# Six distance slots, evenly split direct stores, norms through PSUM, and unread products on TensorE

**Profile.** How to read it: one execution, slowest core, us unless ns; L and a number is a source line. 1 busy time by engine, 2 the same in 40 slices (tenths; PEclk the granted TensorE clock), 3 DMA queues, 4 the chain that set the end, 5 groups by cost and what they waited for, 6 DMA issues and landing times.

```text
span 859.4 us, 18395 instructions
## 1 busy us (share of the span) xinstructions
PE 668.5 (78%) x5073; PEld 550.0 (64%) x5074; DVE 634.7 (74%) x1880; ACT 429.4 (50%) x929; POOL 278.8 (32%) x429
## 2 busy tenths in 40 slices
PE   4877765008884577850699999999999999999993
PEld 3655554003331266740599998998988898999983
DVE  5899975599998869993467777777777777777762
ACT  2776754766876535430344444444444444444440
POOL 4465553356530005777002222222222221222211
PEclk9999987559998777665699999999999999999997
DMA  4556785631040073786201111111111111111000
GB/s 159 182 170 181 185 183 55 188 126 16 15 124 23 0 223 105 232 267 203 85 27 32 51 51 49 49 49 49 44 38 41 47 48 50 51 51 51 30 10 1
DMA packets 74262, 76.08 MB, mean 89 GB/s; under 512 B 25896, under 2 KB 67821, under 8 KB 73966
## 3 DMA queue, kind: packets, MB, share of 16 engines
q1 hardware_dynamic: 64374, 49.74, 21.2%
q0 software_dynamic: 6944, 17.01, 5.7%
q10 hardware_dynamic: 2880, 8.55, 3.2%
HBM read 52.16 MB, written 23.22 MB: 88 GB/s over the span
## 4 chain that ended last, share of the span: by engine, by line
PE 53%; DVE 22%; POOL 10%; issue 6%; DMA 6%; SPq 1%; ACT 1%; DVEq 0%; POOLq 0%; ACTq 0%
PE bank L1318 8%; PE bank L1319 8%; PE bank L1320 8%; PE bank L1337 8%; PE bank L1336 8%; PE bank L1335 8%; POOL sorted_rows L524 7%; DVE work L952 4%; DVE work L876 3%; DMA w_mem<-in_x 3%; POOL work L507 2%; PE bank L1302 2%; DVE w_mem L808 2%; DMA work<-w_mem 2%; DVE w_mem L741 1%
## 5 line engine op out<-in xcount | busy, mean ns | idle before, releaser
L721 ACT ACTIVATE work<-bank,b_s,relu_scale 128x256 f32<-128x256 f32 x312 | 159.3, 561 | 202.6 <-PE bank L1320 198.1
L533 POOL DMA_INDIRECT out<-work x78 | 86.2, 1105 | 355.9 <-DVE work L1158 335.3
L1318 PE MATMUL bank<-work,w_mem 128*128 128x256 f16 x624 | 171.1, 274 | 1.0 <-DVE work L1131 1.0
L1319 PE MATMUL bank<-work,w_mem 128*128 128x256 f16 x624 | 171.1, 274 | 0.0
L1320 PE MATMUL bank<-work,w_mem 128*128 128x256 f16 x624 | 171.1, 274 | 0.0
L1337 PE MATMUL bank<-w_mem 128*128 x624 | 170.1, 273 | 0.0
L1335 PE MATMUL bank<-w_mem 128*128 x624 | 170.1, 273 | 0.0
L1336 PE MATMUL bank<-w_mem 128*128 x624 | 170.1, 273 | 0.0
L1141 DVE CAST w_mem<-work 128x512 f16<-128x512 f32 x156 | 66.3, 425 | 117.3 <-ACT work L721 115.9
L1143 DVE TENSOR_TENSOR w_mem<-work,w_mem 128x512 f16<-128x512 f32 x156 | 108.0, 692 | 5.4
L1236 PE MATMUL bank<-w_mem,diag 128*128 128x512 f32 x128 | 69.4, 624 | 21.4 <-ACT w_mem L622 10.5
(11 more groups left out here) (215 smaller groups left out, 1240.8 us busy)
## 6 DMA issues: line engine op xcount, KB each, us to landing
work<-sorted_rows SPq DMA_DIRECT2D x39, 260.0 KB, 2.6
w_mem<-in_x SPq DMA_DIRECT2D x32, 256.0 KB, 3.2
w_mem<-in_L_ffn_W ACTq DMA_DIRECT2D x8, 1024.0 KB, 7.3
w_mem<-in_L_ffn_W SPq DMA_DIRECT2D x8, 1024.0 KB, 9.7
work<-in_x SPq DMA_DIRECT2D x6, 1024.0 KB, 6.6
w_mem<-in_ctx SPq DMA_DIRECT2D x32, 77.0 KB
b_all<-in_ctx SPq DMA_DIRECT2D x8, 308.0 KB
sorted_rows<-pad_rows SPq DMA_DIRECT2D x9, 260.0 KB, 3.2
```

The lines of the kernel that those rows point to most:

```text
L533: gp.indirect_dma_start(out_rows, bass.IndirectOffsetOnAxis(ap=tile_in[:, q, t, C_ID:C_ID + 1].bitcast(I32), axis=0), y_o[:, q % OUTS, t, ...
L721: last = sc.activation(h_f[:, j, (c % 2) * TR:(c % 2 + 1) * TR], bank[1 + j][:, (c % 2) * TR:(c % 2 + 1) * TR], ACT.Relu, bias=b1_s[:, bas ...
L1318: te.matmul(to, hi, x_hi[:, u, d, :], start=(d == 0), stop=False)
L1319: te.matmul(to, hi, x_lo[:, u, d, :], start=False, stop=False)
```

**Starting point.**

| what | us |
|---|---|
| median of 3 runs | 861.62 (861.01 to 864.06) |
| the profiled execution, its time / its span | 861.18 / 859.4 |
| TensorE, VectorE, ScalarE, GpSimd busy | 668.5, 634.7, 429.4, 278.8 |
| VectorE busy from 40 to 60 us | 19.83 of 20 |
| L767 and L780 at 133.11 and 134.98 us, GpSimd idle | 0.15 and 0.17 |
| share of the DMA engines, 60 to 80 / 100 to 120 us | 0.59 / 0.99 |
| issues of direct stores, queue of SyncE | 137.37 to 155.52, 16 of them |
| issues of direct stores, queue of ScalarE | 144.05 to 155.64, 8 of them |
| first operation after the last direct store landed | 160.08, VectorE L852 |
| first products of the moves, L1264 | 304.98 |
| first to last indirect scatter, L524 | 327.54 to 408.69 |
| first transposes / first products of the experts | 414.68 / 418.22 |

**Task.**

```python
def _align_one(small, large):                    # small: 77x256, large: 256x256
    D = _pairwise_euclidean(small, large)        # sqrt(max(aa + bb - 2 ab, 0))
    R = _dtw_cost(D)                             # r = d + min(up, left, diagonal)
    i_idx, j_idx, valid = _backtrack(R, T_small, T_large)
    contrib = small[i_idx] * valid[:, None]
    return zeros((T_large, d)).at[j_idx].add(contrib)

x = x + vmap(_align_one)(ctx_1024, _layernorm(x))
xt = _layernorm(x).reshape(-1, 256)
idx, gates = argmax, max of softmax(xt @ Wr + br)
xn = layernorm(xt) * ln_g + ln_b
h = relu(xn @ W1[idx] + b1[idx])
y = (h @ W2[idx] + b2[idx]) * gates
x = x + y
```

**Change tried.** The distances get 6 slots (`b % SLOTS`) instead of 4. For each of the last 6 batches the queue of SyncE issues two of the four direct stores and the queue of ScalarE the other two; before, the first two of these batches went through SyncE's queue whole. The reciprocal deviations `rstd`, the result `turned` of the last Newton step and its square `turned_2` live in PSUM bank 7; a copy brings the result to `rstd_2` in SBUF. Bank 6 alone takes what banks 6 and 7 held. TensorE computes products that nothing reads: 12 ahead of the path's transposes, 8 behind them, and 50 ahead of the experts.

```diff
-SHARED = 28
 DIRECT = GROUPS[-1][1]
+SHARED = DIRECT
+SLOTS = 6
...
-        dist = area(4, SEG, SW + 1, parts=T)
+        dist = area(SLOTS, SEG, SW + 1, parts=T)
...
-        rstd = area(AR, AT)
         rstd_2 = area(B, AT)
         newton = area(AR, AT)
+        rstd, turned, turned_2 = (bank[7][:, n * AR * AT:(n + 1) * AR * AT].rearrange("p (b t) -> p b t", b=AR) for n in range(3))
...
             def finish_dist(i, q):
                 b, r = i * AR + q, q % 4
-                after(pool, sig[f"dist_stored{r}"], 16 * i)
+                after(pool, sig[f"dist_stored{b % SLOTS}"], 16 * (b // SLOTS))
...
-                sc.activation(c_logits[0:T, bass.ds(b, 1), :].rearrange("p b e -> p (b e)"), bank[6 + u][0:T, 0:E], ACT.Copy)\
+                sc.activation(c_logits[0:T, bass.ds(b, 1), :].rearrange("p b e -> p (b e)"), bank[6][0:T, u * E:(u + 1) * E], ACT.Copy)\
...
-                ve.scalar_tensor_tensor(out=rstd_2[:, i * AR + q, :], in0=newton[:, q, :], scalar=-3.0, in1=rstd[:, q, :], op0=ALU.add, op1=ALU.mult)\
-                    .then_inc(sig["rstd_ready"], 1)
+                ve.scalar_tensor_tensor(out=turned[:, q, :], in0=newton[:, q, :], scalar=-3.0, in1=rstd[:, q, :], op0=ALU.add, op1=ALU.mult)\
+                    .then_inc(sig["turned_ready"], 1)
+
+            def keep_rstd(i, q):
+                dve.wait_ge(sig["turned_ready"], i * AR + q + 1)
+                ve.tensor_copy(rstd_2[:, i * AR + q, :], turned[:, q, :]).then_inc(sig["rstd_ready"], 1)
 
             def norm_square(i, q):
                 b = i * AR + q
-                after(dve, sig["dist_done"], b - 3)
-                dve.wait_ge(sig["rstd_ready"], b + 1)
-                ve.tensor_tensor(xx[:, q, :], rstd_2[:, b, :], rstd_2[:, b, :], ALU.mult).then_inc(sig["xx_squared"], 1)
+                dve.wait_ge(sig["rstd_ready"], b + 1)
+                ve.tensor_tensor(turned_2[:, q, :], turned[:, q, :], rstd_2[:, b, :], ALU.mult).then_inc(sig["xx_squared"], 1)
+
+            def norm(i, q):
+
+                b = i * AR + q
+                after(dve, sig["dist_done"], b - 3)
                 dve.wait_ge(sig["xx_squared"], b + 1)
-                ve.tensor_scalar(xx[:, q, :], xx[:, q, :], -0.25 * D * EPS, float(D), ALU.mult, ALU.add).then_inc(sig["xx_ready"], 1)
+                ve.tensor_scalar(xx[:, q, :], turned_2[:, q, :], -0.25 * D * EPS, float(D), ALU.mult, ALU.add).then_inc(sig["xx_ready"], 1)
...
             def products(i, q):
                 b, u = i * AR + q, q % 2
                 after(pe, sig["d2_ready"], b - 1)
-                after(pe, sig["c_logits_kept"], b - 1)
...
+                after(pe, sig["c_logits_kept"], b)
                 for c in range(KD):
-                    last = te.matmul(bank[6 + u][0:T, 0:E], c_t[:, u, c, 0:T], c_t[:, u, c, W0:TW], start=(c == 0), stop=(c == KD - 1))
+                    last = te.matmul(bank[6][0:T, u * E:(u + 1) * E], c_t[:, u, c, 0:T], c_t[:, u, c, W0:TW], start=(c == 0), stop=(c == KD - 1))
...
+            def keep_busy(to, count):
+
+                for _ in range(count):
+                    te.matmul(to[:, :], ones_h[:, :], ones_h[:, :].unsqueeze(1).to_broadcast([P, 4, P]), start=True, stop=True)
+
+            pe.wait_ge(sig["block_kept"], NCH * SEG - 3)
+            keep_busy(bank[0], 12)
             pe.wait_ge(sig["path_done"], 1)
...
+            keep_busy(bank[0], 8)
             pe.wait_ge(sig["path_read"], 1)
...
             pe.wait_ge(sig["table_ready"], 1)
             pe.wait_ge(sig["lo_kept"], 2 * E * CHUNKS)
+            pe.wait_ge(sig[f"scattered{(NG - 2) % SETS}"], GT * 16 * len(range((NG - 2) % SETS, NG, SETS)))
+            keep_busy(bank[6], 50)
```

More of the change, by code:

```diff
@@ L286, in store_direct @@
             eng.dma_start(cost[32 * QUAD[k] + b:32 * QUAD[k] + b + 1, 1 + LAG * k:1 + LAG * k + T, 1:SW + 1],
-                          dist[0:T, q, k, 1:SW + 1]).then_inc(sig[f"direct_stored{q}"], 16)
+                          dist[0:T, b % SLOTS, k, 1:SW + 1]).then_inc(sig[f"direct_stored{b % SLOTS}"], 16)
         def places(n):
@@ L327, in store_dist @@
                 if b < DIRECT:
-                    sp.dma_start(dist_dram[b:b + 1, :, :, :].rearrange("b k t j -> t (b k) j"), dist[:, q, :, :]).then_inc(sig[f"dist_stored{q}"], 16)
+                    sp.dma_start(dist_dram[b:b + 1, :, :, :].rearrange("b k t j -> t (b k) j"), dist[:, b % SLOTS, :, :]).then_inc(sig[f"dist_stored{b % SLOTS}"], 16)
                 else:
@@ L343, in load_cost @@
                 if k == 0:
-                    for r in range(AR):
-                        sp.wait_ge(sig[f"dist_stored{r}"], 16 * len(range(r, last, AR)))
+                    for r in range(SLOTS):
+                        sp.wait_ge(sig[f"dist_stored{r}"], 16 * len(range(r, last, SLOTS)))
                 sp.dma_start(cost[32 * QUAD[k] + first:32 * QUAD[k] + last, 1 + LAG * k:1 + LAG * k + T, :].rearrange("p t j -> p (t j)"),
@@ L361, in _ @@
             sp.wait_ge(sig["x_logits_done"], B)
-            for u in range(AR):
-                sp.wait_ge(sig[f"direct_stored{u}"], 16 * SEG * len([b for b in range(DIRECT, B) if b % AR == u]))
+            for u in range(SLOTS):
+                sp.wait_ge(sig[f"direct_stored{u}"], 16 * SEG)
             for e in reversed(range(EARLY, E)):
@@ L493, in finish_dist @@
                     pool.wait_ge(sig["a_cleared"], 4)
-                gp.tensor_tensor(dist[:, r, :, 1:SW + 1], corr[:, r, :].rearrange("p (k j) -> p k j", k=SEG),
+                gp.tensor_tensor(dist[:, b % SLOTS, :, 1:SW + 1], corr[:, r, :].rearrange("p (k j) -> p k j", k=SEG),
                                  root[:, r, :].rearrange("p (k j) -> p k j", k=SEG), ALU.add).then_inc(sig["dist_ready"], 1)
@@ L786, in centre_router @@
                     dve.wait_ge(sig["small_t_done"], 1)
-                    ve.tensor_copy(small_t[:, :], bank[7][:, 384:384 + N_SMALL]).then_inc(sig["small_kept"], 1)
+                    ve.tensor_copy(small_t[:, :], bank[6][:, 384:384 + N_SMALL]).then_inc(sig["small_kept"], 1)
                     dve.wait_ge(sig["wr_sum_done"], 1)
@@ L790, in centre_router @@
                         for c in range(KD):
-                            ve.scalar_tensor_tensor(out=c_t[:, u, c, W0:TW], in0=bank[7][:, 0:E], scalar=-1.0 / D, in1=wr[:, c, :],
+                            ve.scalar_tensor_tensor(out=c_t[:, u, c, W0:TW], in0=bank[6][:, 0:E], scalar=-1.0 / D, in1=wr[:, c, :],
                                                     op0=ALU.mult, op1=ALU.add).then_inc(sig["wr_centred"], 1)
@@ L825, in _ @@
             pipeline(dve, B, AR, [(2, invert), (5, square_dist), (2, newton_product), (1, moments), (2, newton_square),
-                                  (5, inverse_root), (2, newton_apply), (0, statistics),
+                                  (5, inverse_root), (2, newton_apply), (0, statistics), (2, keep_rstd),
                                   (2, normalise), (2, norm_square), (2, centre_router), (2, small_terms), (2, norm)], peel=B // AR)
@@ L838, in _ @@
                 link(ve.tensor_tensor(corr[:, r, :], corr[:, r, :], rsq[:, r, :], ALU.mult))
[L839 to L843, removed]
+                dve.wait_ge(sig[f"dist_stored{b % SLOTS}"], 16 * (b // SLOTS))
+                ve.tensor_tensor(dist[:, b % SLOTS, :, 1:SW + 1], corr[:, r, :].rearrange("p (k j) -> p k j", k=SEG),
                                  root[:, r, :].rearrange("p (k j) -> p k j", k=SEG), ALU.add).then_inc(sig["dist_ready"], 1)
@@ L848, in _ @@
             dve.wait_ge(sig["cost_loaded"], 16 * SEG * len(GROUPS))
-            for u in range(AR):
-                dve.wait_ge(sig[f"direct_stored{u}"], 16 * SEG * len([b for b in range(DIRECT, B) if b % AR == u]))
+            for u in range(SLOTS):
+                dve.wait_ge(sig[f"direct_stored{u}"], 16 * SEG)
             inside_rows = inside.rearrange("p (r j) -> p r j", j=S)
@@ L1170, in _ @@
             for c in range(KD):
-                last = te.matmul(bank[7][:, 0:E], ones_f[:, :], wr[:, c, :], start=(c == 0), stop=(c == KD - 1))
+                last = te.matmul(bank[6][:, 0:E], ones_f[:, :], wr[:, c, :], start=(c == 0), stop=(c == KD - 1))
             last.then_inc(sig["wr_sum_done"], 1)
             pe.wait_ge(sig["ident_made"], 1)
-            te.transpose(bank[7][:, 384:384 + N_SMALL], small_in[:, :], ident[0:N_SMALL, 0:N_SMALL]).then_inc(sig["small_t_done"], 1)
+            te.transpose(bank[6][:, 384:384 + N_SMALL], small_in[:, :], ident[0:N_SMALL, 0:N_SMALL]).then_inc(sig["small_t_done"], 1)
             def turn(i, q):
```

**Effect.** The kernel now needs 0.62% less time.

The changed kernel takes 853.89 us (median of 20 runs, 848.78 to 862.25); the kernel before took 859.88 us beside it (20 runs, 855.79 to 864.06). The ratio is 0.9938, 95% interval [0.9921, 0.9955]: faster by 6.0 us by the medians and by 5.3 us by the ratio, where 15 us were forecast. The ratio goes by the 19 fast runs; the one of 862.25 us is a slow one.

What follows compares the result with a forecast made beforehand. The prediction took VectorE to pace the 32 distance batches until about 143 us, with transfers binding from 100 to 130 us. Its terms, 9 + 2 + 3 + 1 = 15 us, gave 847 us, range 838 to 856.

Steps and rivals of the forecast that it cites:

- VectorE sets the pace, and tiny operations on 128x2 elements wait for GpSimd: Distance batches, until about 143 us: VectorE binds; a PSUM input ends three operations' wait on GpSimd, 1.0 us per batch.
- What is given back within VectorE: Distance batches: added copy and slower PSUM reads cost about 0.2 us; a third of the wait moves to the normalisations.
- 0.45 us over about 20 batches, 9 us: Distance batches: 3.4 us each, 9 us saved in all; nothing gained from 100 to 130 us, where transfers bind.
- The end of the stage: Last distances' store: six slots remove a 5.03 us wait; ScalarE's twelve issues run to 153.5 instead of 155.6 us: 2 us.
- Unread products ahead of the moves, 3 us: Moves: their products at full clock instead of 0.50, so GpSimd's row of scatters starts 3 us sooner.
- Fifty products ahead of the experts, 1 us: Experts' first products: full clock worth 2 us, but the clock may be down again, so 1 us counted.
- The forecast's own case for the other side: Batches queue behind transfers, VectorE's wait moves whole to normalisations, both clocks fall before use: 861 us; chance of slower 0.01.

**Why the prediction was half right.**

The main cause of the outcome: the shorter operations on VectorE do bring the time of a batch from 3.87 to about 3.3 us, but the tokens' loads were in time for the old pace only. In every fourth batch a load of 1 MB of weights delays them: one of them landed 6.1 us after its issue, where the new pace wants it after 4.6 us. VectorE waits 1.2 to 1.6 us each time, 5.7 us in four waits; so four batches take 14.6 us instead of 13.2. With the weights in four smaller loads, same bytes, no load of tokens from 28 to 90 us takes more than 4.5 us, these waits are gone, and the changed kernel takes 846.7 us instead of 853.9 us. Up to 3 us of these 7 are another thing, a sooner start of the first two batches. The same edit in the kernel before gives 859.4 against 861.0 us, no certain difference.

- **VectorE sets the pace, and tiny operations on 128x2 elements wait for GpSimd: right.** With one input in PSUM they fell from 538, 537 and 424 ns to 153, 160 and 142 ns, 1.04 us per batch; forecast was 1.0. (Of the two durations with GpSimd idle that the forecast took from the kernel before, the one at 133.11 us has GpSimd starting at 133.14; another such operation at 132.65 us, with GpSimd idle throughout, also took 0.15 us.) The norms through PSUM alone, without the rest of the change, gave 856.8 against 859.8 us, ratio 0.9960 [0.9934, 0.9986]. The Trainium skill, "SBUF — State Buffer", section "SBUF: two separate sides", describes a pair of ports that VectorE and GpSimd hold in turn, one whole instruction at a time; the trace agrees: in the kernel before, the VectorE operation issued at 61.87 us ended at 62.45, 0.02 us after GpSimd's of 61.70 to 62.43.
- **What is given back within VectorE: about right.** The copy costs 0.14 us per batch, and the two normalisations went from 422 to 568 ns each, 0.29 us. 1.04 - 0.14 - 0.29 = 0.6 us per batch; 0.45 had been forecast, from 3.87 down to 3.4 us per batch.
- **"0.45 us over about 20 batches, 9 us": wrong, the main miss.** The forecast let transfers bind only from 100 to 130 us; from 60 to 80 us the DMA engines' mean share is 0.59, and it hides the delay of a single load. From the 11th to the 22nd a batch gained 0.20 us, and the 22nd came 4.4 us sooner instead of about 9; the four waits for tokens up to there add up to 5.7 us, and 4.4 + 5.7 = 10.1, so they cover what is missing. The term was 9 us and measured 4.4 at that point, 2.8 at the last batch, since two of the last batches instead of one met TensorE at half clock (4.6 and 4.9 us each instead of 3.15).
- **The end of the stage: right in kind, its size not settled.** Forecast were 2 us for six slots and evenly split direct transfers; the gain of the stage rose from 2.8 us at the last batch to 5.9 us behind the last store, 3.1 us. But with the norms through PSUM alone, and four slots, it rose from 2.8 to 4.9 us as well, so that only 1.0 us of the 3.1 needed the slots and the split (single traces; two of the same code differ by 1.3 us at this point). These two alone, in the kernel before, ended the stage 3.7 us sooner and gave 857.4 against 859.8 us, ratio 0.9973 [0.9946, 1.0000]. The waits of 5.03 and 1.03 us for a slot are gone, while ScalarE's issues took 10.52 us in place of 11.59 in spite of being twelve instead of eight: 0.88 us each, where 0.79 had been forecast.
- **Unread products ahead of the moves, 3 us: too high.** At full clock the first scatter came 20.1 us behind the first move instead of 22.6, 2.5 us nearer; four kernels without these products have 22.2 to 23.0 us. But the twelve products ended after the path was ready, and the transposes behind them came 0.76 us later than their input allowed (the walk's end moved 5.7 us ahead, they moved 4.97 at their reader): 1.7 us net.
- **Fifty products ahead of the experts, 1 us: nothing seen in the changed kernel.** The clock fell 0.9 us after the experts' first product. From that product to the end it took 440.7 us; the four kernels without these products have 440.8 to 441.2. With the weights in quarters the clock held, and it took 439.2, 1.6 to 2 us less. One trace shows this, and why the clock held there is open. All the unread products alone, without the rest of the change, gave 856.9 against 859.8 us, ratio 0.9960 [0.9936, 0.9983]; from the end of the first stage to the end of the kernel 2.7 us.

So the sum was 15 us: 9 for the norms' tiny operations, 2 for the stores, 4 for the products. Read off the traces, up to the last batch, from there to the end of the first stage, and behind it, were 2.8, 3.1 and 1.8, 7.7 together, and 6.0 by the medians. The forecast's own case for the other side had the faster batches queue behind the transfers; it was true, only not to the whole of the gain. The three parts alone gave 3.1, 2.4 and 2.9 us by their medians, 8.4 together; the intervals are wide enough for that and for 6.

**What to carry to other kernels.**

When an engine is made quicker in a loop with prefetched inputs, compare the time from the load's issue to its use at the new pace (here 4.6 us) with the slowest landing, not the median one (6.2 against 3.3 us), and not with the mean share of the DMA engines. Large loads that nobody needs soon can be cut into equal parts, one per iteration; here that gave nothing certain before the engine was quick and 7 us after, up to 3 us of them by a sooner start. Products that only keep the clock up must end before the result that the same queue waits for.

**What was unexpected of the hardware.**

- In the changed kernel the DMA engines moved 192 GB/s with the loads of 1 MB and 210 GB/s with the quarters, both from 40 to 90 us; a mean share of 0.65 hid a wait in every fourth batch.
- After 50 products back to back TensorE had two short groups of transposes, 0.66 us each, and then the experts' products. In the changed kernel, with 4.4 us between the last unread product and the first used one (406.5 to 410.96), the clock fell 0.9 us later; with the unread products alone, 4.25 us (410.4 to 414.65), it fell 0.3 us later; in the changed kernel with quarters, 3.8 us (400.65 to 404.47), it stayed at 1.00.
- The twelve products in front of the path's transposes took 4.45 us in the changed kernel, as the clock was at 0.50 from 292.4 to 295.8 us, and 2.76 us in the one with quarters, where it stayed at 1.00. There it fell at 293.6 us instead, 1.4 us after the first move (292.21), and the first scatter came 21.7 us after the first move rather than 20.1. Between the two kernels this part is 7.8 us apart in time.
